# Eight-core graph network with LSTM units on Trainium2: where output groups 0 and 1 are turned and normalised, relative to the last LSTM unit

### What does this kernel compute?

```python
def _L1_gnn_ref(x, adj, Wg0, bg0, Wg1, bg1, Wih, Whh, bih, bhh):
    h = relu(einsum('ts,bsh->bth', adj, x @ Wg0 + bg0))
    h = relu(einsum('ts,bsh->bth', adj, h @ Wg1 + bg1))
    for p in range(1, MAX_SKIP + 1):                  # 1..4
        nw = Tv // p
        wins = h[:, :nw * p, :].reshape(Bv * nw, p, Hd)
        last = _lstm_last(Wih[p-1], Whh[p-1], bih[p-1], bhh[p-1], wins)   # p steps, last hidden state
        idx = jnp.arange(nw) * p + (p - 1)
        h = h.at[:, idx, :].set(last.reshape(Bv, nw, Hd))
    return h

x = _layernorm(x + _L0_gnn_ref(x, adj, ...))
x = _layernorm(x + _L1_gnn_ref(x, adj, ...))          # batches, times and features are 128 each
```

### What was edited?

For TensorE, the residual of group 1 is added directly behind that of group 0, ahead of the last unit's input products; the turns of both groups (high parts of 0 and 1, then low parts of 0 and 1) follow the input products and precede the state products. For VectorE, statistics and moments of group 1 come directly behind those of group 0, ahead of the last unit's cell products; until now the statistics stood between cell sum and hidden state, and the moments behind the last unit. Nothing is computed that was not computed before.

```diff
@@ TensorE
                     if n == len(UNITS) - 1:
 
                         add_residual(0)
+                        add_residual(1)
                     lstm_input(n)
                     if n == len(UNITS) - 1:
-                        turn_h([0])
+                        turn_h([0, 1])
                     lstm_state(n)
-            add_residual(1)
-            turn_h([1])
             for g in range(GROUPS_PER_STREAM, GROUPS):
                 add_residual(g)
             turn_h(range(GROUPS_PER_STREAM, GROUPS))
@@ VectorE
                     if n == len(UNITS) - 1:
                         layer_norm(1, 0)
+                        layer_norm(1, 1)
                     if n not in PRODUCTS_AHEAD:
                         cell_products(n)
                     if n not in SUMS_AHEAD:
                         cell_sum(n)
                     if n in LOW_BEHIND_SUM:
                         hidden_low(LOW_BEHIND_SUM[n])
-                    if n == len(UNITS) - 1:
-                        layer_norm_statistics(1, 1)
                     if slot == P1_AT:
                         bias_u1(GROUPS - 1)
...
-            layer_norm_moments(1, 1)
             layer_norm(1, 2)
```

### What did one profiled run look like?

The page is one execution under the profiler, slowest core; times in us unless marked ns, Lnnn a source line. Parts: engine busy times, 40 slices in busy tenths (PEclk is TensorE's granted clock), DMA queues, the critical chain, the costliest instruction groups (busy, mean ns, idle before and its releaser), DMA issues.

```text
span 232.3 us, 5143 instructions; the slowest of 8 cores (231.0 to 232.3 us)
## 1 busy us (share of the span) xinstructions
PE 216.0 (93%) x1389; PEld 135.4 (58%) x1389; DVE 187.8 (81%) x432; ACT 182.4 (79%) x321; POOL 63.0 (27%) x79
## 2 busy tenths in 40 slices
PE   6999999999989898999999999999999999999930
PEld 6866666666655533444444477765454767788720
DVE  2479999999999899999998595569887866867782
ACT  2499999999987799999999466278978778787552
POOL 3486767585840100000000059400000000000241
PEclk9999999999999999999999999999999999999995
DMA  5972754569300000000000000000000000000013
GB/s 104 265 201 58 254 145 134 137 136 306 146 3 3 0 0 0 1 1 3 0 0 0 0 1 3 0 3 0 0 3 3 0 3 0 1 4 0 0 51 137
DMA packets 6796, 12.22 MB, mean 53 GB/s; under 512 B 880, under 2 KB 2032, under 8 KB 6640
## 3 DMA queue, kind: packets, MB, share of 16 engines
q1 hardware_dynamic: 6624, 11.82, 18.0%
q10 hardware_dynamic: 144, 0.07, 0.1%
HBM read 10.83 MB, written 1.05 MB: 51 GB/s over the span
## 4 chain that ended last, share of the span: by engine, by line
PE 53%; ACT 19%; issue 12%; DVE 9%; POOL 2%; DMA 1%; ACTq 0%; DVEq 0%; POOLq 0%
PE ps L721 9%; ACT store L978 9%; PE ps L883 9%; PE ps L851 5%; ACT agg L970 5%; PE ps L842 4%; PE ps L843 4%; DVE chan_st L1199 3%; ACT store L1006 2%; PE ps L738 2%; PE ps L742 2%; PE ps L737 2%; PE ps L780 2%; PE ps L787 2%; PE ps L808 2%
## 5 line engine op out<-in xcount | busy, mean ns | idle before, releaser
L1057 ACT ACTIVATE store<-ps,gate_bias 128x256 f32<-128x256 f32 (+2 forms) x78 | 40.0, 562 | 8.9 <-PE ps L851 3.9
L1199 DVE BATCH_NORM_STATS2 chan_st<-store 128x6 f32<-128x512 f32 x63 | 40.3, 677 | 0.0
L978 ACT ACTIVATE store<-ps 128x512 f32<-128x512 f32 x64 | 36.7, 600 | 2.9 <-DVE chan_st L1199 1.2
L1006 ACT ACTIVATE store<-store,bn_shift,bn_scale 128x1024 f32<-128x1024 f32 (+1 forms) x33 | 36.8, 1187 | 1.6 <-DVE bn_shift L1188 1.6
L634 POOL TENSOR_TENSOR half_ring<-x_ring,half_ring 128x512 f16<-128x512 f32 x28 | 32.4, 1167 | 16.0 <-ACT half_ring L983 15.9
L721 PE MATMUL ps<-store,w_rows 128*128 128x512 f32 x64 | 30.5, 598 | 1.6 <-ACT store L1006 0.8
L609 POOL TENSOR_TENSOR ln_rstd<-ln_var,minus_half 128x4 f32<-128x4 f32 x7 | 7.2, 1023 | 78.2 <-DVE ln_minus_mean L1316 78.0
L843 PE MATMUL ps<-store,lstm 128*128 128x256 f16 (+5 forms) x102 | 24.9, 283 | 0.0
L696 PE MATMUL ps<-agg,w 128*128 128x512 f16 x64 | 24.2, 379 | 0.7 <-DVE agg L1130 0.6
L842 PE MATMUL ps<-store,lstm 128*128 128x256 f16 (+5 forms) x102 | 24.6, 283 | 0.0
L1130 DVE TENSOR_TENSOR agg<-ps,agg 128x512 f16<-128x512 f32 x32 | 21.7, 677 | 3.5 <-ACT agg L970 3.2
(11 more groups left out here) (158 smaller groups left out, 437.9 us busy)
## 6 DMA issues: line engine op xcount, KB each, us to landing
x_ring<-x_nbd SPq DMA_DIRECT2D x28, 256.0 KB, 3.9
rows<-x_nbd SPq DMA_DIRECT2D x4, 256.0 KB, 8.1
lstm_rows<-wih_t SPq DMA_DIRECT2D x1, 1024.0 KB, 10.1
lstm_rows<-whh_t SPq DMA_DIRECT2D x1, 768.0 KB, 11.3
out<-rows SPq DMA_DIRECT2D x3, 256.0 KB, 2.6
w_rows<-w_t SPq DMA_DIRECT2D x2, 128.0 KB, 4.7
out<-rows SPq DMA_DIRECT2D x2, 128.0 KB, 2.6
wg_sb<-wg SPq DMA_DIRECT2D x2, 64.0 KB, 3.7
```

Of the source, the lines that this page charges most:

```text
L978: nc.scalar.activation(store[:, h, c * BANK:(c + 1) * BANK], ps[:, CH_BANKS[c % CH_RING][h], :], ACT.Copy).then_inc(chan_stored, 1)
L1006: nc.scalar.activation(hidden, hidden, ACT.Relu, bias=bn_shift[:, h:h + 1], scale=bn_scale[:, h:h + 1])\
L1057: nc.scalar.activation(unit_act(n, gate), ps[:, u.banks[j], 0:u.cols], ACT.Tanh if gate == G else ACT.Sigmoid, bias=gate_bias[:, row:row + ...
L1199: nc.vector.bn_stats(chan_st[:, h, c, :], stored).then_inc(chan_stats, 1)
```

### What were the times without the change?

| what | value |
|---|---|
| time, median of 3 (lowest to highest) | 234.46 us (234.08 to 234.97) |
| the profiled execution's own time | 233.84 us |
| its span, slowest core | 232.3 us |
| busy TensorE / VectorE / ScalarE / GpSimd | 216.0 / 187.8 / 182.4 / 63.0 us |
| share of the ending chain: TensorE / ScalarE / issue / VectorE | 53% / 19% / 12% / 9% |
| granted TensorE clock, that core | 0.986 |

### Faster or slower?

New time over old: 1.0083, so slower.

| | before | after |
|---|---|---|
| time, median (lowest to highest, 9 runs each) | 234.22 us (233.6 to 234.97) | 236.18 us (235.12 to 236.43) |
| ratio after to before, with its 95% interval | | 1.0083 (1.0067 to 1.0098) |
| span of the profiled execution, slowest core | 232.3 us | 234.2 us |
| busy TensorE / VectorE / ScalarE / GpSimd | 216.0 / 187.8 / 182.4 / 63.0 us | 216.1 / 187.9 / 182.2 / 62.9 us |

The kernel became slower by 0.83%, that is 0.0083 x 234.22 = 1.94 us (1.57 to 2.30 by the interval). No engine does more work: the busy times agree within 0.2 us. What differs is the order, and with it the waits.

A forecast was written before the change was run, and what follows sets the result against it. The prediction took the last unit as bound first by TensorE up to the turns, then by VectorE, with the rest following at fixed distance; delays less savings gave +1.66 us, forecast 236.0 us, range 235.1 to 236.7 us.

The forecast's parts named there:

- sum of +1.66 us: Last unit up to group 2's statistics: they start at 224.79 instead of 223.13, so the kernel is 1.66 us slower.
- Group 0's statistics start 1.10 us later: Last unit's turns: group 0's turn ends at 218.00 instead of 216.90, its statistics begin at about 218.11 instead of 217.01.
- Two norms ahead of the cell product make it 2.59 us late: VectorE, last unit: one group took 1.49 us, two take 2.98, so the cell product begins at 221.09, 2.59 us later.
- The gates are ready before that and cost nothing: Last unit's gates: late by 1.34 us at most, ready before the cell product at 221.09.
- The hidden state, rid of group 1's statistics, is late by only 1.76 us: Last unit's hidden state, no longer waiting for group 1's statistics: high part starts at 222.71 instead of 220.95.
- The low part is late by the same 1.76 us: Low part of the last unit's hidden state: ends at 224.13 instead of 222.37.
- The time left by group 1's moments is taken up by the wait for group 2's turn: Between low part and group 2's statistics: only the turn remains, an estimated 0.66 us, where moments filled 0.76 us.
- The alternative named beside the forecast: TensorE hides the added 1.1 us, group 0 read at 217.01: about +0.6 us, 235.0 us; within 0.5% had chance 0.23.

### Why was the prediction right, and where its terms were off?

The forecast was 236.0 us (235.1 to 236.7), from a sum of +1.66 us (on the 234.46 us then known that makes 236.12, so the forecast lies 0.1 us below its own sum); measured were 236.18 us, against 234.22 before (ratio 1.0083, 1.0067 to 1.0098). In the trace the stretch from group 0's first residual product to group 2's statistics grew by 1.70 us, and from there to the first scaling of group 3 both traces take 3.77 us.

**The main cause** is where VectorE's queue now waits. The two norms were moved ahead of the cell products of the last unit, which is the only work whose result the last two groups wait for; and TensorE now finishes group 0's turn (the products that lay its hidden states onto its residual, the high float16 parts first, then the low ones) among the turns of both groups. VectorE idles 1.95 us for group 0's turn (0.82 before), then runs 2.86 us of norms, and the cell product starts 2.50 us later. With the same work ahead of the state products, but group 0 turned completely before group 1, the kernel lost 0.82 us instead (+0.74 in that stretch). With only the moments of group 1 put back behind the unit, it lost 1.40 us (+0.94 in the stretch). With VectorE's new order alone, and the gates in time, it lost 2.32 us. With TensorE's new order alone it lost 1.31 us (+0.95 in the stretch): group 0 was read 1.12 us later, and the cell product also waited 0.21 us for the late gates. So of the 1.70 us in the stretch 0.95 come with TensorE's order by itself, and the moments of group 1, ahead of the cell products, add the other 0.75; of these, 0.19 are a longer hidden state whose reason is open. (The split holds in this order; VectorE's order alone cost 2.3 us or more in the stretch, of which TensorE's order then gave back some 0.6.) Late state products alone do not explain the loss, and neither does a longer sum of work: every engine's busy time stayed within 0.2 us.

Point by point:

- *Group 0's statistics start 1.10 us later, by the second residual (0.86 us) and the turning products (0.06 us each).* Measured 1.13.
- *Two norms ahead of the cell product make it 2.59 us late.* Measured 2.50. The term was the distance of 1.49 us from statistics to cell product, counted twice; the distance from one norm to the next is 1.43 us, so the two take 2.86 and not 2.98. Before, the gates and not the norm ended those 1.49 us: the cell product followed the first gate by 1.01 us, as it did with TensorE's new order alone, where it waited for the gates.
- *The gates are ready before that and cost nothing.* Held: they came 1.38 us later than before (1.34 at most had been allowed), and ScalarE began them 2.13 us ahead of the cell product. They cost nothing only because VectorE was later still; with the second norm away, the cell product did wait for them.
- *The hidden state, rid of group 1's statistics, is late by only 1.76 us.* Measured 1.58. Besides the 0.09 of the cell product, the tanh followed that product by 1.11 us, not the 1.21 taken over: with all gates done long before, the second product followed the first by 0.33 us (221.27 to 221.60) instead of 0.43 (218.50 to 218.93). In all three kernels in which VectorE came later than the gates this was 0.32 or 0.33 us, in the three in which the gates came last 0.43.
- *The low part is late by the same 1.76 us.* Here the step was wrong in kind: it assumed that the distance from high to low part stays at 0.99 us. It became 1.19, so the low part was late by 1.77, and the two misses cancelled. No run shows why it became longer.
- *The time left by group 1's moments is taken up by the wait for group 2's turn, 0.66 instead of 0.76 us.* Measured 0.69. Putting the moments back filled this wait again.

The nearness of the sum (1.66 against 1.70) is in part luck: two errors of 0.2 us had opposite signs. Against the timed difference of 1.94 us (1.57 to 2.30) the sum lies inside the interval; what the other 0.24 us are, if anything, was not tried. The alternative named beside the forecast, about +0.6 us if group 0 were read as early as before, comes near the +0.82 us of the kernel with group 0 turned first, where group 0 was read that early. Its reason, that only VectorE's reordering would then remain, does not hold by itself: VectorE's new order with TensorE's old one lost 2.32 us, because group 1 was turned so late that VectorE stood 1.61 us at its statistics.

### What carries over to other kernels?

Before work that is ready is put ahead in an in-order queue, ask which later instruction stands behind it and whether something waits for that one: here norms that nothing urgent waited for delayed the cell products that everybody waited for. Work with slack is best left where the engine would wait anyway, as the moments of group 1 were between a low part and the turn that follows it. When one engine serves two groups for another, finish the first group completely, so that its reader can start: here that was worth 0.96 of the 1.70 us.

### What did the runs show of the hardware?

After the change, one core's group 2 statistics were 0.18 us later than the others' (10.91 us instead of 10.73). Its timeline, and its stretches (busy time of TensorE, its weight loads, VectorE, ScalarE, GpSimd; then the granted clock, DMA share and GB/s):

```profile
222.69 0.68 PE L922 MATMUL ps<-ident,store 128*128 128x128 f16 x8 [1.38 <-DVE store L1413]
223.81 1.04 PE L922 MATMUL ps<-ident,store 128*128 128x128 f16 x8 [0.44 <-DVE store L1423]
```

```profile
219.50:221.30 1.80, 1.80 (x5) 0.50 (x3) 1.69 (x13) 0.67 (x2) 1.37 (x3) 1.00 0.00 0
221.30:222.60 1.30, 0.01 (x1) 0.00 (x0) 0.94 (x5) 0.96 (x4) 0.95 (x2) 1.00 0.02 6
222.60:223.40 0.80, 0.68 (x8) 0.57 (x8) 0.58 (x2) 0.80 (x3) 0.00 (x0) 1.00 0.03 10
223.40:224.60 1.20, 0.79 (x8) 0.82 (x8) 0.33 (x2) 1.20 (x5) 0.00 (x0) 0.66 0.10 39
```

TensorE was idle for 1.38 us ahead of the high turns and for 0.44 us ahead of the low ones. The high turns still ran at the full granted clock, 2.4 GHz; the mean of 0.66 in the next stretch says that the clock fell within it to the lower level, 1.2 GHz, and the low turns took 1.04 us instead of 0.68. With only VectorE's order changed, where TensorE was idle for 1.94 us ahead of the high turns, such low turns took 1.04 or 1.05 us on four cores and 0.92 on one, and group 2's statistics came as late as 11.53 us behind the first residual product instead of 11.33. The Trainium skill ("TensorE: Matmul & The Clock Gate", Part 1) has the clock at 1.2 GHz when idle and 2.4 GHz when busy; the trace agrees with these two levels. Before the change no core showed such low turns (0.67 to 0.69 us), and neither did the three other kernels tried, in which the gap ahead of the high turns was 0.77 us at most. So with the longer gaps single cores lost about 0.2 us on top of the order; the gap was not varied by itself.

The 0.20 us that the hidden state took longer is unexplained. In the three kernels with the change's whole order on VectorE, the float32 hidden state followed the start of the high part by 0.59 to 0.62 us on every core; in the other three, the kernel before among them, by 0.39 to 0.41. A small GpSimd product of group 1 lies next to it in those three; it took 0.25 us where it began while VectorE's product ran, and 0.20 where it began ahead of it. The Trainium skill ("GPSIMD Engine Reference", 1. Specifications) has GpSimd's SBUF interfaces shared with VectorE, with contention when the VectorE instruction has two SBUF inputs, and the longer GpSimd product agrees with that. But with only VectorE's order changed that product ended 0.1 us behind the start of the high part and took 0.20 us, and the delay was there all the same, so the sharing was not shown to be its cause; it was not tried further.
